# Routing stage of a graph-layer-plus-experts kernel: which queue stores the gates, how the experts load, where a block's expert is counted

## The edit

Six edits, all in the routing and the transfers beside it:

1. The store of the gates moves from SP's queue to ACT's, right after ACT's exponential; ACT waits there for the event `gates`.
2. Experts 0 to 2 are issued together, each counted by a semaphore of its own, and only then waited for. Expert 3 is loaded when the first gather has landed.
3. `ranks(0)` and `ranks(1)` become one pass over all 25 tiles, behind the block starts. Slots are counted in tokens (block size times blocks), so the block start is added to the rank before the one product and one reduction; the second product and reduction over `oh` go.
4. `gate_pairs` is set after the block starts and not before them, and POOL's second instruction waits for a new event `gate_sum`, set between DVE's product and reduction.
5. A block's expert is counted on 64 partitions, one block each (`expert_col`), put on a diagonal, and spread by a TensorE product with ones (event `block_rows`). `beq` and `bef` of 1024 elements go; `block_hot` is one comparison instead of two instructions.
6. The second run of constant products has 14 instead of 20.

```diff
@@ POOL
             event("gate_pairs").wait(pool)
             c(pool.tensor_tensor(gate_parts[:, :, :, :], oh[:, :, :, :], gates[:, :, :].unsqueeze(3).to_broadcast([P, NODE_TILES, 2, NX]), ALU.mult))
+            event("gate_sum").wait(pool)
             c(pool.tensor_tensor(cm[:, 0:NODE_TILES, :], gate_parts[:, :, 0, :], gate_parts[:, :, 1, :], ALU.add))
@@ DVE
             place_tokens(0)
-            ranks(0)
             place_tokens(1)
...
-            event("gate_pairs").set(v)
...
-            c(v.tensor_scalar(xrow_i[:, :], xrow_i[:, :], 7, None, ALU.arith_shift_right))
+            c(v.tensor_scalar(xrow_i[:, :], xrow_i[:, :], 7, 7, ALU.arith_shift_right, ALU.logical_shift_left))
...
+            event("gate_pairs").set(v)
+            for i, (a, b) in enumerate(ROUTED):
+                ins = v.tensor_tensor(rank[:, a:b, :], count_ps(i, 0).rearrange("p (t x) -> p t x", x=NX), front[i][:, :, 0:b - a].rearrange("p x t -> p t x"), ALU.add)
+            c(ins)
+            c(v.tensor_tensor(rank[:, :, :], rank[:, :, :], x_first.unsqueeze(1).to_broadcast([P, NODE_TILES, NX]), ALU.add))
+            c(v.tensor_tensor(picked[:, :, :, :], oh[:, :, :, :], rank[:, :, :].unsqueeze(2).to_broadcast(sh), ALU.mult))
+            event("gate_sum").set(v)
+            c(v.tensor_reduce(pos[:, :, :], picked[:, :, :, :], AX.X, ALU.add))
...
-            v.tensor_copy(hi_r[:, :, :], hi_i[:, :, :])
+            v.tensor_copy(hi_f[:, :, :], hi_i[:, :, :])
             c(v.tensor_copy(lo_f[:, :, :], lo_i[:, :, :]))
-            c(v.tensor_tensor(picked[:, :, :, :], oh[:, :, :, :], x_base.unsqueeze(1).unsqueeze(1).to_broadcast(sh), ALU.mult))
-            c(v.tensor_reduce(hi_f[:, :, :], picked[:, :, :, :], AX.X, ALU.add))
-            c(v.tensor_tensor(hi_f[:, :, :], hi_f[:, :, :], hi_r[:, :, :], ALU.add))
...
+            c(v.tensor_scalar(x_inc, x_end, 1.0 / P, None, ALU.mult))
             c(v.tensor_copy(xinc_i[:, :], x_inc))
             event("blocks").set(v)
+            c(v.tensor_scalar(ends_of[:, :], x_inc[0:BLOCKS, :], part[0:BLOCKS, 0:1], 0.0, ALU.is_le, ALU.add, accum_out=expert_col[:, :]))
+            c(v.tensor_scalar(expert_diag[:, :], ident[0:BLOCKS, 0:BLOCKS], expert_col[:, 0:1], None, ALU.mult))
+            event("block_diag").set(v)
             event("slot_sum").wait(v)
...
-            event("gates").wait(v)
-            c(v.tensor_tensor(beq[:, :, :], x_inc.unsqueeze(1).to_broadcast(sb_), iota_row[:, 0:BLOCKS].unsqueeze(2).to_broadcast(sb_), ALU.is_le))
-            c(v.tensor_reduce(bef[:, :], beq[:, :, :], AX.X, ALU.add))
-            c(v.tensor_scalar(be_i[:, :, 0], bef[:, :], float(NX - 1), None, ALU.min))
+            event("block_rows").wait(v)
+            expert_row = bank[4][:, 0:BLOCKS]
+            c(v.tensor_scalar(be_i[:, :, 0], expert_row, float(NX - 1), None, ALU.min))
...
-            v.tensor_tensor(block_hot[:, :, 1:], beq[:, :, 0:NX - 1], beq[:, :, 1:], ALU.subtract)
-            c(v.tensor_scalar(block_hot[:, :, 0], beq[:, :, 0], -1.0, 1.0, ALU.mult, ALU.add))
+            c(v.tensor_tensor(block_hot[:, :, :], be_i[:, :, 0:1].to_broadcast(sb_), iota_i[:, 0:NX].unsqueeze(1).to_broadcast(sb_), ALU.is_equal))
@@ SP
             for e in range(WB - 1):
-                load_expert(e, e, 48 * (e + 1))
-            event("gates").wait(sp)
-            sp.dma_start(x3_table[:, D:ROW].rearrange("(t p) x -> p t x", p=P), cm[:, :, :]).then_inc(s_gt, 16)
-            load_expert(WB - 1, WB - 1, 48 * WB)
+                expert_dmas(e, e, landed[e])
+            for e in range(WB - 1):
+                sp.wait_ge(landed[e], 48)
+                sp.sem_inc(f_w.sem, 1)
+
+            sp.wait_ge(s_xg[0], 16)
+            load_expert(WB - 1, WB - 1, 96)
@@ ACT
             event("dexp").set(act)
+            event("gates").wait(act)
+            act.dma_start(x3_table[:, D:ROW].rearrange("(t p) x -> p t x", p=P), cm[:, :, :]).then_inc(s_gt, 16)
@@ PE
             done(ins, event("slot_sum"))
-            idle_products(20)
+            event("block_diag").wait(pe)
+            pe.matmul(bank[4][:, 0:BLOCKS], ones[0:BLOCKS, :], expert_diag[:, :], start=True, stop=True).then_inc(event("block_rows").sem, 1)
+            idle_products(14)
```

More of the change, by code:

```diff
@@ L392, in build @@
         lo_i = sb("lo_i", [P, NODE_TILES, 2], I32)
-        hi_r = sb("hi_r", [P, NODE_TILES, 2])
         hi_f = sb("hi_f", [P, NODE_TILES, 2])
@@ L400, in build @@
         beq = sb("beq", [P, BLOCKS, NX])
-        bef = sb("bef", [P, BLOCKS])
+        ends_of = sb("ends_of", [BLOCKS, NX])
+        expert_col = sb("expert_col", [BLOCKS, 1])
+        expert_diag = sb("expert_diag", [BLOCKS, BLOCKS])
         tri = sb("tri", [P, P])
@@ L471, in build @@
         s_wx, f_w = sem("s_wx"), Stage(sem("f_w"))
+        s_we = [sem(f"s_we{i}") for i in range(WB - 2)]
         s_xg = [sem(f"s_xg{i}") for i in range(XB)]
@@ L1112, in place_tokens @@
                                        seq[i][:, :, :].rearrange("p x t -> p (x t)"), 0.0, ALU.mult, ALU.add))
[L1114 to L1121, removed]
             for i in range(len(GROUPS)):
@@ L1135, in _ @@
             c(v.tensor_tensor(gates[:, :, 1], gates[:, :, 1], gates[:, :, 0], ALU.mult))
-            event("gate_pairs").set(v)
-            x_cnt, x_nb, x_inc, x_base = (xrow[:, i, :] for i in range(4))
+            x_cnt, x_slots, x_end, x_first = (xrow[:, i, :] for i in range(4))
             c(v.tensor_scalar(x_cnt, front[1][:, :, ROUTED[1][1] - ROUTED[1][0]], 1.0, float(P - 1), ALU.max, ALU.add))
             c(v.tensor_copy(xrow_i[:, :], x_cnt))
-            c(v.tensor_scalar(xrow_i[:, :], xrow_i[:, :], 7, None, ALU.arith_shift_right))
[L1142 to L1145, removed]
+            c(v.tensor_scalar(xrow_i[:, :], xrow_i[:, :], 7, 7, ALU.arith_shift_right, ALU.logical_shift_left))
+            c(v.tensor_copy(x_slots, xrow_i[:, :]))
+            c(v.tensor_tensor_scan(x_end, ones[:, 0:NX], x_slots, 0.0, ALU.mult, ALU.add))
+            c(v.tensor_tensor(x_first, x_end, x_slots, ALU.subtract))
+            event("gate_pairs").set(v)
[3 more added lines that the diff above has]
+            c(v.tensor_tensor(rank[:, :, :], rank[:, :, :], x_first.unsqueeze(1).to_broadcast([P, NODE_TILES, NX]), ALU.add))
+            sh = [P, NODE_TILES, 2, NX]
+            c(v.tensor_tensor(picked[:, :, :, :], oh[:, :, :, :], rank[:, :, :].unsqueeze(2).to_broadcast(sh), ALU.mult))
+            event("gate_sum").set(v)
+            c(v.tensor_reduce(pos[:, :, :], picked[:, :, :, :], AX.X, ALU.add))
             c(v.tensor_copy(pos_i[:, :, :], pos[:, :, :]))
@@ L1148, in _ @@
             c(v.tensor_scalar(lo_i[:, :, :], pos_i[:, :, :], P - 1, None, ALU.bitwise_and))
-            v.tensor_copy(hi_r[:, :, :], hi_i[:, :, :])
+            v.tensor_copy(hi_f[:, :, :], hi_i[:, :, :])
             c(v.tensor_copy(lo_f[:, :, :], lo_i[:, :, :]))
-            sh = [P, NODE_TILES, 2, NX]
-            c(v.tensor_tensor(picked[:, :, :, :], oh[:, :, :, :], x_base.unsqueeze(1).unsqueeze(1).to_broadcast(sh), ALU.mult))
-            c(v.tensor_reduce(hi_f[:, :, :], picked[:, :, :, :], AX.X, ALU.add))
-            c(v.tensor_tensor(hi_f[:, :, :], hi_f[:, :, :], hi_r[:, :, :], ALU.add))
             c(v.tensor_scalar(hi_f[:, NODE_TILES - 1, :], hi_f[:, NODE_TILES - 1, :], beyond[:, 0:1], None, ALU.add))
@@ L1170, in _ @@
                 low_hot(m)
+            x_inc = x_cnt
+            c(v.tensor_scalar(x_inc, x_end, 1.0 / P, None, ALU.mult))
             c(v.tensor_copy(xinc_i[:, :], x_inc))
             event("blocks").set(v)
+            c(v.tensor_scalar(ends_of[:, :], x_inc[0:BLOCKS, :], part[0:BLOCKS, 0:1], 0.0, ALU.is_le, ALU.add, accum_out=expert_col[:, :]))
+            c(v.tensor_scalar(expert_diag[:, :], ident[0:BLOCKS, 0:BLOCKS], expert_col[:, 0:1], None, ALU.mult))
+            event("block_diag").set(v)
             event("slot_sum").wait(v)
@@ L1179, in _ @@
             event("slots").set(v)
-            sb_ = [P, BLOCKS, NX]
-            event("gates").wait(v)
-            c(v.tensor_tensor(beq[:, :, :], x_inc.unsqueeze(1).to_broadcast(sb_), iota_row[:, 0:BLOCKS].unsqueeze(2).to_broadcast(sb_), ALU.is_le))
-            c(v.tensor_reduce(bef[:, :], beq[:, :, :], AX.X, ALU.add))
-            c(v.tensor_scalar(be_i[:, :, 0], bef[:, :], float(NX - 1), None, ALU.min))
+            event("block_rows").wait(v)
+            expert_row = bank[4][:, 0:BLOCKS]
+            c(v.tensor_scalar(be_i[:, :, 0], expert_row, float(NX - 1), None, ALU.min))
             c(v.tensor_scalar(be_i[:, :, 1], be_i[:, :, 0], WB - 1, None, ALU.bitwise_and))
@@ L1202, in _ @@
             copy_weights(1)
-            v.tensor_tensor(block_hot[:, :, 1:], beq[:, :, 0:NX - 1], beq[:, :, 1:], ALU.subtract)
-            c(v.tensor_scalar(block_hot[:, :, 0], beq[:, :, 0], -1.0, 1.0, ALU.mult, ALU.add))
+            sb_ = [P, BLOCKS, NX]
```

(18 more changed lines are left out.)

## The computation

```python
# 3125 nodes of 256 values, 50000 edges
x = x + gnn(layernorm(x), src, dst, edge_type)   # attention over edges, Wo, residual, layernorm
xn = layernorm(x)
logits = xn @ gate_w + gate_b                    # 16 experts
top_probs, top_idx = top_k(softmax(logits), 2); top_probs /= top_probs.sum()
# each token's two experts: (silu(xn @ w1[e]) * (xn @ w2[e])) @ w3[e], weighted by the gate
x = x + sum over the two experts
```

## Baseline

| what | value |
|---|---|
| median of 3 runs | 1179.59 us (1176.64 to 1183.46) |
| the profiled execution's own time | 1180.55 us |
| its span, first to last instruction | 1178.8 us |
| TensorE busy with products | 1001.7 us, 85% of the span |
| DVE / ACT / POOL busy | 907.2 / 659.4 / 715.7 us |
| chain that ended last | TensorE 41%, POOL 21%, DVE 17%, "issue" 14%, DMA 3% |

### Profiler output for the unedited kernel

The page is one execution under the profiler, slowest core; times in us unless marked ns, Lnnn a source line. Parts: engine busy times, 40 slices in busy tenths (PEclk is TensorE's granted clock), DMA queues, the critical chain, the costliest instruction groups (busy, mean ns, idle before and its releaser), DMA issues.

```text
span 1178.8 us, 23743 instructions
## 1 busy us (share of the span) xinstructions
PE 1001.7 (85%) x7010; PEld 802.5 (68%) x7011; DVE 907.2 (77%) x1899; ACT 659.4 (56%) x2363; POOL 715.7 (61%) x707
## 2 busy tenths in 40 slices
PE   4998867877788779778888789957999999999997
PEld 1445545666566656656666566735999999999996
DVE  5867999999999999999999988995444444444442
ACT  3733468898898889889888755743111111111111
POOL 3646667777777777777777285602555454445553
PEclk9998989999999999999999999767999999999998
DMA  6337878888888887888788720265444446554332
GB/s 204 123 128 214 250 240 256 274 246 261 266 259 261 263 266 252 248 263 267 256 264 257 241 73 10 99 232 148 96 106 101 107 100 170 136 151 104 53 51 28
DMA packets 112992, 215.76 MB, mean 183 GB/s; under 512 B 19403, under 2 KB 57211, under 8 KB 112891
## 3 DMA queue, kind: packets, MB, share of 16 engines
q0 software_dynamic: 47488, 132.68, 40.2%
q1 hardware_dynamic: 63723, 80.57, 21.1%
q10 hardware_dynamic: 1680, 1.31, 0.4%
HBM read 191.96 MB, written 22.54 MB: 182 GB/s over the span
## 4 chain that ended last, share of the span: by engine, by line
PE 41%; POOL 21%; DVE 17%; issue 14%; DMA 3%; ACT 1%; SPq 1%; DVEq 1%; POOLq 0%; ACTq 0%
POOL ring L610 18%; PE qe_ps L1856 15%; PE bank L1865 9%; PE bank L1856 5%; DVE ring L850 4%; DVE ring L844 2%; POOL ring L626 2%; PE qe_ps L1775 2%; DVE acc L862 1%; PE qe_ps L1599 1%; PE bank L1599 1%; PE qe_ps L1671 1%; DMA ring<-kv_table,src_idx 1%; DVE score L856 1%; PE qe_ps L1845 1%
## 5 line engine op out<-in xcount | busy, mean ns | idle before, releaser
L610 POOL DMA_INDIRECT ring<-kv_table,src_idx x440 | 425.1, 966 | 150.5 <-issue 128.5
L1453 ACT ACTIVATE wv<-ring,wgt 128x64 f32<-128x64 f32 x1628 | 405.8, 339 | 0.5
L1671 PE MATMUL qe_ps<-q,hot_t 128*128 x1320 | 197.8, 287 | 102.2 <-DVE ring L850 99.6
L1671 PEld LDWEIGHTS qe_ps<-q,hot_t 128*128 128x128 bf16 x1320 | 117.8, 101 | 159.1 <-issue 135.9
L668 POOL DMA_INDIRECT out<-y_st,slot_i x64 | 117.6, 1837 | 160.7 <-DMA out<-y_st,slot_i 89.1
L1568 ACT ACTIVATE act<-qe_ps 128x512 f32<-128x512 f32 x64 | 38.2, 597 | 296.3 <-PE bank L1856 150.3
L1856 PEld LDWEIGHTS qe_ps<-xg_t,ring 128*128 128x128 f32 x1536 | 183.0, 193 | 4.9 <-ACT xg_t L1563 1.0
L1856 PE MATMUL qe_ps<-xg_t,ring 128*128 128x128 f32 x1536 | 183.6, 277 | 1.3 <-ACT xg_t L1563 1.3
L1711 PE MATMUL bank<-wv,hotf 128*128 128x260 f32 x588 | 161.0, 402 | 7.0 <-DVE acc L862 7.0
L850 DVE TENSOR_TENSOR ring<-ring,qe_ps 128x512 f32<-128x512 f32 x220 | 149.0, 678 | 0.6 <-PE qe_ps L1671 0.5
L844 DVE TENSOR_TENSOR ring<-ring,bank 128x1024 f32<-128x1024 f32 x110 | 133.4, 1213 | 6.3 <-DMA ring<-kv_table,src_idx 5.9
(11 more groups left out here) (332 smaller groups left out, 1509.8 us busy)
## 6 DMA issues: line engine op xcount, KB each, us to landing
ring<-in_w SPq DMA_DIRECT2D x48, 512.0 KB, 5.0
d_row<-d_rows SPq DMA_DIRECT2D x55, 256.0 KB, 5.7
t_row<-t_rows SPq DMA_DIRECT2D x55, 256.0 KB
ring<-kv_table,src_idx POOLq DMA_INDIRECT x440
kv_table<-ring SPq DMA_DIRECT2D x25, 256.0 KB, 2.0
out<-acc SPq DMA_DIRECT2D x26, 128.0 KB, 1.7
x_table<-ring SPq DMA_DIRECT2D x26, 128.0 KB, 1.9
ring<-in_x SPq DMA_DIRECT2D x12, 256.0 KB, 8.8
```

Of the source, the lines that this page charges most:

```text
L610: pool.indirect_dma_start(ring[:, u, place(g) * D:(place(g) + 2) * D], None, kv_table, bass.IndirectOffsetOnAxis(ap=src_idx[:, 4 * g + u:4 ...
L1453: ins = act.activation(wv[:, g % WV_N, u, h, 0:HD], v_rows(g)[:, u, h * HD:(h + 1) * HD], ACT.Copy, scale=w[:, col:col + 1])
L1671: ins = pe.matmul(q_ps[p % AHEAD][:, u * D:(u + 1) * D], hot_t[:, p // 4 % HB_N, hot_cols(p, u)], tile_of(q3, q_tiles[p % 4])[:, k * D:(k ...
```

## On the chip

Change in run time: -1.0%.

The changed kernel takes 1169.22 us (median of 6 runs, 1167.13 to 1170.04) against 1181.53 us for the kernel before (median of 6, 1176.64 to 1186.48). The ratio is 0.9898, 95% interval 0.9871 to 0.9925: 9 to 15 us faster. The profiled execution took 1169.29 us with a span of 1167.5.

A forecast was written before the change was run, and what follows sets the result against it. TensorE's unbroken block loop shifts whole, so its start bounds: the first gather, released by the store of the gates. 6.7 + 1.9 = 8.6 us off 1180.55 gives 1171.9; the median, 0.96 lower, 1171.0 (range 1166.5 to 1176.5).

The forecast's parts named there:

- Ranks in one pass: Routing on DVE: ranks(0) leaves its place between the two place_tokens, 2.06 us less before the block starts.
- Block starts to the first one-hot: DVE's chain: 0.07 us less from ranks, 1.95 from faster casts, 0.95 given back to POOL's work.
- The bound of 1.75: DVE beside POOL: most given back, in us, if the two sums that read PSUM are slowed too.
- Wait for the store: First gather: store lands by 799.5, before slots at 802.3, so the gather starts at 802.5, 5.6 us earlier.
- Landing: POOL's first gather: with expert 3 behind it, it lands in the median 2.7 us instead of 5.0.
- rival B: First gather keeps its 5.0 us landing: gain 7.5 us, time 1172.1; chance 0.12.
- Filler as the new limit: TensorE's 14 constant products end at 806.4, 1.2 us after the rows land; first products at 807.4, 6.7 earlier.
- Clock: TensorE's first block: runs at full clock after a shorter gap, 5.45 - 3.57 = 1.9 us less.
- Rival A: TensorE's clock falls anyway before the first block: gain 6.7 us, time 1172.9; chance 0.15.
- The sum: Whole kernel: 6.7 us from earlier first products plus 1.9 from the clock, 8.6 in all.
- Rival C: Store of the gates starved beside the expert loads, gather starts where it did: time 1177.3, no change; chance 0.11.
- Rival D: ACT held issuing the store, so its one-hots and slot_sum are late: 5.8 us later, time 1185.4; chance 0.05.

The follow-up runs named there:

- e8: The changed kernel with gate_pairs set before the block starts again and no wait for gate_sum; one run, 1170.53 us.
- e3: The changed kernel with the store of the gates back on SP's queue, behind the landing of the three experts; ratio 0.9907 to the kernel before.
- e4: The changed kernel with expert 3 loaded once the store of the gates has landed, beside the first gather and not behind it; one run, 1170.53 us.
- e7: The changed kernel without the 14 constant products behind the slots; one run, 1172.99 us.
- e0: Control: the changed kernel with only the expert number DVE waits with masked by 15; 1171.01 us (median of 6), ratio 0.990 to the kernel before.
- e6: The changed kernel with the experts counted on all partitions again, by a comparison of 1024 elements and its reduction; one run, 1175.83 us.
- e2: The kernel before with only the ranks in one pass and gate_pairs behind the block starts; ratio 0.9983.
- e1: The kernel before with only the store on ACT's queue, experts 0 to 2 together and expert 3 behind the first gather; ratio 0.9939.

## Review

### Why the prediction was right

The waits fell as forecast and in the order forecast; some terms were sized wrong, and none of them decided the outcome.

- *Ranks in one pass.* 2.06 forecast, 2.17 measured to the block starts.
- *Block starts to the first one-hot.* 1.07 forecast (0.07 + 1.95 - 0.95), 1.35 measured. POOL took back less: the sum lost 0.55 instead of 0.75, and the cast behind the reduction ran at 0.19, where 0.2 of waiting had been allowed for; 0.12 went into the start of the reduction. The bound of 1.75, in which PSUM readers are caught as well, can be dropped: both ran their usual time beside POOL. The rule of the Trainium skill weighed there (SBUF — State Buffer, "Who interferes with whom") agrees with this trace for the sums, two SBUF inputs caught (1.11 against 0.58 in e8) and one not. The casts have one SBUF input and were caught as well (1.43 against 0.17); no row tells in which mode they ran.
- *Wait for the store.* It was to vanish, and did: 2.40 measured, 2.5 forecast. The store landed at 797.3, 2.5 us before the slots. It was to be served at the latest behind the experts, by 799.5 with a first load at 781.74, which is 17.8 after it; it came 17.6 after. That this fits is partly luck, since the term for the experts was too small: 14.1 from the first load to their landing forecast, 16.3 measured (SP begins to wait for the gather at 796.0), and 16.9 in e3. The rate taken, 375 GB/s, came late (240 GB/s from the first load until 784, 381 in 788 to 792). What made up for it is the 3.5 added for the store: it landed 1.3 behind the experts.
- *Landing.* 5.0 to 2.7 forecast, 2.86 measured; e4 shows that the expert beside it was the cause and kills rival B.
- *Filler as the new limit.* Forecast: its end 1.2 us behind the landing. Measured: rows landed by 803.02, turning from 803.59, 0.6 later. The small product took 0.66 and not 0.4, the 14 products 4.57 and not 4.9. And the 0.99 from landing to first products was added to the filler's end, where only 0.74 follows (803.75 to 804.49). These make about half of what the start gained beyond the forecast (7.59 against 6.7); the rest lies in the two items on DVE. The 14 products are also the least steady term: 4.2 to 5.2 us in the six profiles that have them, by when the clock came up.
- *Clock.* 1.9 forecast, 1.63 measured. The first block's price at full clock had been taken from the third's 3.57; it takes 3.81 to 3.82 in all eight profiles with the clock up. Why it is 0.25 longer stays open. Rival A did not come about; e7 shows what it would have cost.

The sum was 8.6; the profile shows 9.2. The medians differ by 12.3 us. The interval of the ratio, 9 to 15 us, holds the 9.2 at its edge. The rest seems to lie outside the change: over the eleven profiles the routing began between 773.41 and 782.06 us with the same instructions ahead of it, and e0 shows 5.7 us at the end. The larger sample agrees: e0's median is 9.1 us below that of 24 executions of the kernel before. That the rest is only this spread is argued, not shown; the kernel before has one profile. So the 1.8 us between 1171.0 and the measured median are no measure of how good the sum is.

Rival C named a real effect, and a price that did not fall due: the small-piece store beside the experts took 11.9 us (11.9 to 14.1 in all kernels that issued it so) instead of 3.9. It stayed hidden for 2.5 us. Rival D did not appear: ACT's issue took 0.39 and its first one-hot followed DVE's at once.

One thing the prediction didn't see is how the edits depend on each other. From the constants, transfers alone give 2.5 us, DVE's edits alone 1.3 (the store went out 1.5 sooner, as the experts had landed), the two with edit 6 and without edit 5 (e6) 6.3, all of them 7.4 to 7.6. Edit 6 by itself was not run: by 0.215 a product, the six more would end the filler 1.3 later (estimate).

### What to carry to other kernels

A stage's start has several feeders, here a transfer, a chain on DVE, the weights and TensorE's filler, some 1 to 3 us apart. Shortening one that doesn't come last gives nothing (e2), and the one removed uncovers the next (e1, e6): list them with their arrival times, and cut them together. A prefetch that isn't needed soon should be held behind the small transfer that is: one wait on the gather's semaphore was worth 1.7 to 1.9 us (e4).

### What the runs showed of the hardware that was not expected

- A store in 64-byte pieces that lands in 3.9 us alone takes 11.9 to 14.1 us beside expert loads that fill the engines (DMA share 1.04 in 784 to 788), and so ends about when they do (1.3 us after them in the changed kernel). The issuing engine is not held: its issue took 0.39 to 0.45 us.
- A cast of 16 elements on DVE stretched from 0.17 to 1.43 us beside one POOL instruction, while additions with one input in PSUM and a reduction beside POOL kept their time. Which operations stand beside POOL's work decided 1.2 us (e8).
- POOL's instruction for the first gather takes 0.99 us, but 1.80 (e1) and 1.90 (e6) beside DVE's comparison of 1024 elements; the rows then landed 3.6 to 3.7 us after its start instead of 2.8.
- 4.6 us of useless products behind the slots saved 2.05 us of the first block (3.82 against 5.87) and cost a start 0.2 to 0.5 us later.
